# Third buffers for gathered rows and results, and a new order of gate/up, z, low parts and maxima within a slot

## The edit

Gathered rows and results get a third buffer each, in memory that the projection weights had; a row gather runs four slots ahead (three before), and a result's copy waits for the addition three slots back (two before). TensorE runs the twelve matmuls of gate/up without a break, then transposes z of the slot before into the bank of that slot's gate/up (before: between the two halves, into the bank of the down product). ScalarE makes a new expert's gate/up high parts and the tanh before z's copies. VectorE makes the gate/up low parts and the gating ahead of z's remainder and the down weights' low part; the maxima come behind the gate/up low parts, except in every fourth group, where they stay ahead, and in the first of the two slots beside group 5, where they come last and the down product comes ahead of z and the maxima's scores.

```diff
@@ -105,7 +105,11 @@
 
 
         wsplit = sb("wsplit", [P, 2, 2, WCOLS], F32R)
-        wqk_sb = sb("wqk_sb", [P, KD, (H + G) * HD], F32)
+        with nc.sbuf_tensor("wqk_sb", [P, KD, (H + G) * HD], F32) as wqk_sb:
+            pass
+        beside = sb("beside", [P, G * T // 2 + 2 * FI], F32)
+        third_in = sb("third_in", [P, D], F32)
+        third_out = sb("third_out", [P, D], F32)
         wo_sb = sb("wo_sb", [P, KD, D], F32)
         bo_sb = sb("bo_sb", [P, D], F32)
         ebias_sb = sb("ebias_sb", [P, NE], F32)
@@ -199,10 +203,12 @@
                      .rearrange("p (k t n) -> p k t n", k=TOPK, t=NT))
 
         q_packs = (q_pack[:, :, :], xT[:, :, :].rearrange("p k n -> p (k n)").bitcast(BF16).rearrange("p (h t) -> p h t", h=H))
-        k_packs = (k_pack[:, :, :], wqk_sb[:, :, :].rearrange("p k n -> p (k n)")[:, 0:G * T // 2].bitcast(BF16)
+        rows_in = (xg[:, 0, :], xg[:, 1, :], third_in[:, :])
+        rows_out = (ysb[:, 0, :], ysb[:, 1, :], third_out[:, :])
+        k_packs = (k_pack[:, :, :], beside[:, 0:G * T // 2].bitcast(BF16)
                    .rearrange("p (g t) -> p g t", g=G))
 
-        zf = (wqk_sb[:, :, :].rearrange("p k n -> p (k n)")[:, G * T // 2:G * T // 2 + 2 * FI]
+        zf = (beside[:, G * T // 2:G * T // 2 + 2 * FI]
               .rearrange("p (a k n) -> p a k n", a=2, k=FK))
         val = vg_sb[:, :, 0:G * HD].rearrange("p t (g d) -> p t g d", g=G)
         val_part = [v_pack[:, :, :, c * HD:(c + 1) * HD] for c in range(3)]
@@ -235,7 +241,7 @@
         we_in = [[sem(f"{part}_in{i}") for i in range(2)] for part in ("gu", "down")]
         base_in = [sem(f"base_in{i}") for i in range(2)]
         stored = [sem(f"stored{i}") for i in range(2)]
-        xg_in = [sem(f"xg_in{i}") for i in range(2)]
+        xg_in = [sem(f"xg_in{i}") for i in range(3)]
         y_out = [sem(f"y_out{i}") for i in range(2)]
         xn_stored = [sem(f"xn_stored{i}") for i in range(2)]
         parts_out = [sem(f"parts_out{i}") for i in range(2)]
@@ -273,6 +279,10 @@
         def col(c, h):
 
             return sm[:, c, HALF[h].start:HALF[h].stop]
+
+        def beside_down(b, g, j):
+
+            return j == BESIDE[g][0] and len(BESIDE[g]) == 2 and g % 4 != 3 and not (b and j == 0)
 
         def pack_half(eng, half, b):
 
@@ -479,12 +489,12 @@
 
                 return bass.IndirectOffsetOnAxis(ap=tab[:, s + 1, 0:1].bitcast(I32), axis=0)
 
-            def gather(s, par, free):
-                if free is not None:
-                    pool.wait_ge(xt_ps, free)
-
-                nc.gpsimd.indirect_dma_start(out=xg[:, par, :], out_offset=None, in_=xn_rows,
-                                             in_offset=rows_of(s)).then_inc(xg_in[par], 16)
+            def gather(s):
+                if s >= 3:
+                    pool.wait_ge(xt_ps, s - 2)
+
+                nc.gpsimd.indirect_dma_start(out=rows_in[s % 3], out_offset=None, in_=xn_rows,
+                                             in_offset=rows_of(s)).then_inc(xg_in[s % 3], 16)
 
             def add_rows(s):
 
@@ -493,7 +503,7 @@
                 pool.wait_ge(y_out[1 - par], 16 + (16 * ((s - 1) // 2 + 1) if s else 0))
                 if s > SPS and s % SPS in (1, 2):
                     pool.wait_ge(att_out, 32 * (s // SPS) + (0 if s % SPS == 1 else 16))
-                nc.gpsimd.indirect_dma_start(out=out, out_offset=rows_of(s), in_=ysb[:, par, :], in_offset=None,
+                nc.gpsimd.indirect_dma_start(out=out, out_offset=rows_of(s), in_=rows_out[s % 3], in_offset=None,
                                              compute_op=ALU.add).then_inc(y_out[par], 16)
 
             def add_attention(b, qt):
@@ -505,8 +515,8 @@
             def sequence(b, last):
                 for g in range(G):
                     for j in BESIDE[g]:
-                        if not (last and j + 3 >= SPS - 1):
-                            gather(SPS * b + (j + 3), 1 - j % 2, SPS * b + (j + 2))
+                        if SPS * b + j + 4 < NSLOT:
+                            gather(SPS * b + j + 4)
                         if b and j in (3, 4):
                             add_attention(b - 1, j - 3)
                         s = SPS * b + j
@@ -520,9 +530,8 @@
             pool.wait_ge(proj_ps, UNITS)
             pool.wait_ge(lo_done, UNITS)
             nc.gpsimd.memset(k_packs[1][QROWS:P], 1.0).then_inc(ones_next, 1)
-            gather(0, 0, None)
-            gather(1, 1, None)
-            gather(2, 0, 1)
+            for s in range(4):
+                gather(s)
             pool.wait_ge(ones_next, 1)
             pool.wait_ge(att_out, 16)
             for each in stored:
@@ -610,7 +619,7 @@
                 act.wait_ge(zt_ps, NT + s + 1)
                 if s >= 2:
                     act.wait_ge(zt_sb, NT + s - 1)
-                S(zf[:, par, :, :], bank(DN, FI).rearrange("p (k n) -> p k n", k=FK), ACT.Copy).then_inc(z_out, 1)
+                S(zf[:, par, :, :], bank(GUB[par], FI).rearrange("p (k n) -> p k n", k=FK), ACT.Copy).then_inc(z_out, 1)
                 act.wait_ge(z_out, s + 1)
                 S(zT[:, par, 0, :, :], zf[:, par, :, :], ACT.Copy).then_inc(zt_high, 1)
 
@@ -644,8 +653,9 @@
 
                 par = s % 2
                 act.wait_ge(dn_ps, NT + s + 1)
-                act.wait_ge(y_out[par], 16 + 16 * (s // 2))
-                S(ysb[:, par, :], bank(DN), ACT.Copy, scale=tab[:, s + 1, 1:2]).then_inc(y_sb, 1)
+                if s >= 3:
+                    act.wait_ge(y_out[1 - par], 16 + 16 * ((s - 3) // 2 + 1))
+                S(rows_out[s % 3], bank(DN), ACT.Copy, scale=tab[:, s + 1, 1:2]).then_inc(y_sb, 1)
 
 
             def minus_maxima(idx, half):
@@ -715,16 +725,19 @@
                             minus_maxima(2 * b + (g // 4 + 1), 1 - g // 4)
                         if s + 1 < NSLOT:
                             x_high(s + 1, 1 - par)
-                        if s:
-                            z_rows(s - 1)
                         if s + 1 < NSLOT:
                             gate_up_high(number)
                         if s < NSLOT:
                             tanh(NT + s, par)
                         ahead = number, first_in(s + 2) if s + 2 < NSLOT else None
+                        down_first = beside_down(b, g, j)
+                        if s >= 2 and down_first:
+                            y_evac(s - 2)
+                        if s:
+                            z_rows(s - 1)
                         if b and j == 0:
                             context_evac(b - 1, 0, PV)
-                        if s >= 2:
+                        if s >= 2 and not down_first:
                             y_evac(s - 2)
                         if b and j == 0:
                             context_evac(b - 1, 1, PV)
@@ -1083,16 +1096,21 @@
                             attention_out(b - 1, 1, PV)
                         if not first and g:
                             context(b, g - 1)
-                        if first and not (last and g >= 4):
+                        with_maxima = first and not (last and g >= 4)
+                        if with_maxima and g % 4 == 3:
                             maxima(G * b + (g + 4), (g + 4) % G)
+                        if s + 1 < NSLOT:
+                            gate_up_low(number)
+                        if with_maxima and g % 4 != 3 and not beside_down(b, g, j):
+                            maxima(G * b + (g + 4), (g + 4) % G)
+                        if s < NSLOT:
+                            gated(NT + s, j % 2)
                         if s:
                             z_rest(s - 1)
                         if 1 < s <= NSLOT:
                             down_low_of(before)
-                        if s + 1 < NSLOT:
-                            gate_up_low(number)
-                        if s < NSLOT:
-                            gated(NT + s, j % 2)
+                        if with_maxima and beside_down(b, g, j):
+                            maxima(G * b + (g + 4), (g + 4) % G)
                         if b and j == 1:
                             attention_out(b - 1, 0, PV)
                         ahead = here, number, first_in(s + 2) if s + 2 < NSLOT else None
@@ -1195,13 +1213,18 @@
             def gate_up(par, place):
                 split_product(bank(GU), lambda a, k: xgT[:, par, a, k, :], place, 0, KD).then_inc(gu_ps, 1)
 
-            def gate_up_half(par, place, half):
-                for k in range(KD // 2 * half, KD // 2 * (half + 1)):
-                    for a, w in ((0, 0), (0, 1), (1, 0)):
-                        last = MM(bank(GUB[par]), xgT[:, par, a, k, :], split_weights(place, w, k * 512),
-                                  start=k == 0 and a == w == 0, stop=k == KD - 1 and a == 1, skip_group_check=True)
-                if half:
-                    last.then_inc(gu_ps, 1)
+            def slot_gate_up(s, place, number):
+                pe.wait_ge(w_low[0], 2 * number)
+                pe.wait_ge(xt_sb, s + 1)
```

(48 more changed lines are left out.)

## The computation

```python
def reference(x, Wq, Wkv, Wo, bo, gate_w, bias, Wg, Wu, Wd, Sg, Su, Sd):   # x: 4 x 256 x 512
    xn = _layernorm(x, axis=-1)
    return x + attention(xn) + ffn(xn)

def attention(x):              # 32 query heads, 8 key/value groups, head size 16, causal
    q = jnp.dot(x, Wq)...; k, v = jnp.dot(x, Wkv)...
    scores = jnp.einsum('bhqd,bhkd->bhqk', q, k)
    scores = jnp.where(causal[None, None], -jnp.inf, scores)
    weights = jax.nn.softmax(scores * (1.0 / HD ** 0.5), axis=-1)
    ctx = jnp.einsum('bhqk,bhkd->bhqd', weights, v)
    return jnp.dot(ctx, Wo) + bo

def ffn(x):                    # 16 experts, top 4, inner size 256, and one shared expert
    scores = jax.nn.sigmoid(x @ gate_w.T) + bias
    topk_w, topk_idx = jax.lax.top_k(scores, TOPK)
    topk_w = topk_w / (jnp.sum(topk_w, axis=-1, keepdims=True) + 1e-20)
    cw = jnp.sum(jax.nn.one_hot(topk_idx, E) * topk_w[..., None], axis=1)
    z = jax.nn.silu(jnp.einsum('th,eih->eti', x, Wg)) * jnp.einsum('th,eih->eti', x, Wu)
    out = jnp.einsum('eti,ehi->th', z * cw.T[:, :, None], Wd)
    return out + jax.nn.silu(x @ Sg.T) * (x @ Su.T) @ Sd.T
```

## Where the time went without the edit

| what | before |
|---|---|
| time, median of 3 runs (lowest to highest) | 522.34 us (519.04 to 522.38) |
| profiled execution, its own time | 523.3 us |
| span of the profile | 521.6 us |
| TensorE matmul busy | 460.2 us (88%) |
| VectorE busy | 362.2 us (69%) |
| ScalarE busy | 282.7 us (54%) |
| GpSimd busy | 195.0 us (37%) |
| mean granted TensorE clock | 0.962 of full speed |
| TensorE busy in 160 to 240, 240 to 320, 320 to 400, 400 to 480 us | 75.30, 71.73, 71.02, 77.98 us of 80 |

### Its profile

One profiled execution on the slowest core, in us unless ns is written; L12 is line 12 of the kernel. 1 busy time (PEld: TensorE's weight loads), 2 busy tenths in 40 slices (PEclk: granted clock), 3 DMA queues, 4 the chain that ended last, 5 costly groups with the idle time before them and its releaser, 6 DMA issues.

```text
span 521.6 us, 9748 instructions
## 1 busy us (share of the span) xinstructions
PE 460.2 (88%) x3074; PEld 344.7 (66%) x3074; DVE 362.2 (69%) x624; ACT 282.7 (54%) x435; POOL 195.0 (37%) x159
## 2 busy tenths in 40 slices
PE   5998999967999989899889889997879999999870
PEld 5777788745767767567657666765557767767630
DVE  7588965665887787748797976597758736965510
ACT  2832423444676577355777565576646537676610
POOL 2121778320344452333224254433443444344321
PEclk9999999998999998899997999999979999999895
DMA  6926746769747438866678858658654433543342
GB/s 262 398 56 157 169 163 201 244 192 164 242 84 186 91 58 268 197 152 104 147 214 238 243 122 182 182 97 240 146 119 82 85 53 69 83 83 62 44 59 40
DMA packets 31878, 77.92 MB, mean 149 GB/s; under 512 B 4049, under 2 KB 11729, under 8 KB 28913
## 3 DMA queue, kind: packets, MB, share of 16 engines
q0 software_dynamic: 11856, 27.27, 28.7%
q1 hardware_dynamic: 18864, 45.92, 28.7%
q10 hardware_dynamic: 1104, 4.06, 3.5%
HBM read 54.04 MB, written 23.07 MB: 148 GB/s over the span
## 4 chain that ended last, share of the span: by engine, by line
PE 45%; DMA 34%; DVE 7%; issue 6%; ACT 4%; POOL 1%; ACTq 0%; DVEq 0%; SPq 0%; POOLq 0%
DMA out<-ysb,tab 23%; PE psum L1201 13%; PE psum L1191 11%; DMA out<-xn 5%; DMA xg<-xn_rows,tab 4%; PE psum L1154 3%; PE psum L1343 3%; PE psum L1221 2%; DVE wsplit L999 2%; PE psum L1242 2%; PE psum L1226 2%; PE psum L1209 1%; PE psum L1331 1%; PE psum L1308 1%; PE psum L1138 1%
## 5 line engine op out<-in xcount | busy, mean ns | idle before, releaser
L1201 PE MATMUL psum<-wsplit,xgT 128*128 x564 | 162.0, 427 | 19.8 <-DVE wsplit L999 19.8
L496 POOL DMA_INDIRECT out<-ysb,tab x47 | 84.8, 1805 | 202.0 <-ACT ysb L648 106.5
L1201 PEld LDWEIGHTS psum<-wsplit,xgT 128*128 128x128 f32 x564 | 105.1, 199 | 40.4 <-issue 22.6
L1191 PE MATMUL psum<-wsplit,zT 128*128 (+1 forms) x330 | 91.3, 413 | 8.2 <-issue 4.6
L486 POOL DMA_INDIRECT xg<-xn_rows,tab x47 | 60.4, 1285 | 43.2 <-PE psum L1242 24.2
L1191 PEld LDWEIGHTS psum<-wsplit,zT 128*128 128x128 f32 x330 | 60.2, 192 | 24.2 <-issue 13.0
L648 ACT ACTIVATE ysb<-psum,tab 128x512 f32<-128x512 f32 x47 | 32.3, 686 | 79.1 <-PE psum L1191 62.4
L984 DVE TENSOR_REDUCE negm<-psum 128x4 f32<-128x512 f32 x64 | 59.4, 954 | 21.0 <-PE psum L1226 20.9
L1052 DVE TENSOR_TENSOR plo<-xn,phi 128x1536 f16<-128x1536 f32 x32 | 56.3, 1758 | 15.4 <-ACT phi L701 13.6
L994 DVE TENSOR_TENSOR xgT<-psum,xgT 128x512 fp32r<-128x512 f32 x47 | 32.3, 688 | 46.2 <-ACT xgT L619 45.6
L695 ACT ACTIVATE xn<-psum 128x1536 f32<-128x1536 f32 x32 | 46.3, 1446 | 21.5 <-PE psum L1316 14.4
(11 more groups left out here) (189 smaller groups left out, 717.1 us busy)
## 6 DMA issues: line engine op xcount, KB each, us to landing
wraw<-wexp SPq DMA_DIRECT2D x17, 1024.0 KB, 7.1
wraw<-wexp SPq DMA_DIRECT2D x17, 512.0 KB, 3.7
q_parts<-stage SPq DMA_DIRECT2D x16, 192.0 KB
xn<-x SPq DMA_DIRECT2D x4, 512.0 KB, 4.9
xn_rows<-xn SPq DMA_DIRECT2D x8, 256.0 KB, 9.7
ctxs<-x SPq DMA_DIRECT2D x8, 256.0 KB, 4.5
out<-ysb SPq DMA_DIRECT2D x8, 256.0 KB, 3.3
out<-xn POOLq DMA_DIRECT2D x8, 256.0 KB, 4.1
```

Of the source, the lines that this page charges most:

```text
L496: nc.gpsimd.indirect_dma_start(out=out, out_offset=rows_of(s), in_=ysb[:, par, :], in_offset=None, compute_op=ALU.add).then_inc(y_out[par] ...
L1191: last = MM(dst, lhs(a, k), split_weights(place, w, c), start=m == 0, stop=m == len(products) - 1)
L1201: last = MM(bank(GUB[par]), xgT[:, par, a, k, :], split_weights(place, w, k * 512), start=k == 0 and a == w == 0, stop=k == KD - 1 and a = ...
```

## A guess before measuring

TensorE was taken to bound the kernel from about 155 to 495 us, so gain could come only from its waits: 522.3 - 11 (low parts) - 4 (rows) + 4 (later maxima) = 511.3 us; forecast 511.5 us, range 503 to 521 us.

## On the chip

The kernel now needs 3.6% less time.

| what | before | after |
|---|---|---|
| time, median of 4 runs (lowest to highest) | 520.79 us (519.04 to 522.38) | 503.30 us (501.86 to 504.71) |
| span of the profile | 521.6 us | 502.9 us |
| mean granted TensorE clock of the profile | 0.962 | 0.964 |
| gathered rows of slot 3 transposed, of slot 46 transposed | 126.9, 478.3 us | 126.6, 459.7 us |

Both were timed side by side here, which gives before a fourth run. The ratio is 0.9635 (95% interval 0.9584 to 0.9686): faster by 3.65%. The two profiles start the slots together and end 43.3 and 43.2 us behind slot 46. So 18.3 of the 18.7 us come from between slot 3 and slot 46.

A forecast was written before the change was run, and what follows sets the result against it.

The forecast's parts named there:

- The series of additions: GpSimd's result additions, about 5.5 us each, set the last 70 us; earlier delivery by TensorE moves the end.
- waits for an expert's low parts: TensorE's ten waits for gate/up low parts, 15.3 us between 170 and 500 us; about 11 us taken back.
- late rows: TensorE's four waits for gathered rows, 5.3 us; gathering a slot earlier takes back about 4 us.
- gave back 4: Scores wait for later maxima at about six of fifteen expert changes, some 0.7 us each: 4 us lost.
- z behind gate/up costs TensorE nothing: In TensorE's slot order, z after gate/up costs 0 us, since z is needed only a slot later.
- The strongest way to a slower end: Loaded VectorE delays scores 2.4 us at most expert changes, additions hold the end: 528 us; slower by over 1% 0.08.

## Looking back

### Why the prediction was right in direction and too small

**Direction and place: right.** TensorE bounds the slots, its matmul counts are unchanged, and its waits shrank. The kernel went from 520.79 to 503.30 us, where 511.5 had been forecast. The gain lies between slot 3 and slot 46 (351.3 us before, 333.0 after), and the end moved with it: in both profiles 43 us follow slot 46. The series of additions was said to set the last 70 us and to let the end move all the same. The end moved; in the chain after, only the last two additions, from 480 us on, are left of the series.

**The net of the waits: right as a sum, less so in its terms.** The forecast took back 11 us from waits for an expert's low parts and 4 from late rows, and gave back 4: net 11. Between slot 3 and slot 46 the waits went from 25.2 to 13.8 us, net 11.4. The low parts gave 7.8 (16.4 to 8.7), not 11. Late rows gave all of their 5.2, not 4. Waits that were new or grew took back 4.8, of which 3.4 us are scores that waited for the maxima or for the DMAs that move them, where 4 had been forecast. And 3.2 us had been left out: before, the down product waited five times for ScalarE to copy z out of the bank that it writes; with z in the gate/up bank this wait is gone.

**The failed step: a wait was priced at its length.** The sum subtracted waits from the time and nothing else, 11 us net. The stretch shrank by 18.3: what the sum lacked most is the clock, which it put at nothing without a reason; 2.4 us that are neither wait nor clock come next. The matmuls behind a wait often ran at the lower clock: before, behind a wait of 3.07 us the next twelve took 5.8 us instead of 3.0, at a granted clock of 0.52. In the stretch, by half of the time that TensorE was busy at it, the lower clock took 9.6 us before and 5.1 after: 4.5 us more gain. In the profiles of before and after, every stretch at the lower clock between these slots began during a wait or at most 2 us behind one of 1.8 us or more; not each such wait had one. The Trainium skill, page "TensorE: Matmul & The Clock Gate", section "HAM oscillation — how this bites in real kernels", describes a kernel whose waits for operands, some 3 to 5 us for a DMA, send TensorE back to 1.2 GHz so that the next matmuls start slow. The traces here agree in that, with six matmuls at 2.92 us behind the wait against 1.64 us elsewhere, but not in the length: waits of 1.9 to 3.2 us were enough, six of the seven for VectorE.

A run that added waits alone bears this out in part. With about 1 us more work on VectorE for each new expert the waits grew by 14.1 us and the stretch by 17.8, of which the clock took 1.8 and 1.9 are not explained. So the price beyond the wait is shown, and its size is not fixed. Over the profiles of all eight kernels the clock took more where the waits were longer, but unevenly: 5.1 us beside waits of 13.8, 3.1 and 3.2 beside 19.3 and 23.4, 20.8 beside 54.1. The mean granted clocks of the runs say the same: 0.964 to 0.974 in four runs after, 0.953 to 0.974 in eleven runs before (two more, over 528 us, left out). By their means, times the spans, about 2.5 us of the whole gain is clock; the lower clock outside the slots is in this too.

**"z behind gate/up costs TensorE nothing": true with VectorE's new order, and understated.** What is neither wait nor clock fell by 2.4 us (316.5 to 314.1). It is 316.5 and 317.0 us in the two kernels that break gate/up in halves, and 314.1 to 314.9 in five of the six that don't (316.0 in the sixth). What in the broken gate/up costs this was not tried. Waits 11.4, clock 4.5 and this 2.4 make the 18.3 us.

**The strongest way to a slower end did not come.** It had the scores wait 2.4 us for late maxima at most changes of expert. The scores waited for VectorE's maxima twice, 1.5 us in all, and three times, 1.9 us, for the DMAs behind them.

**The main cause.** The new order within a slot, with the larger share, and the third buffers took waits from TensorE, 25.2 to 13.8 us between slot 3 and slot 46, and with them time at the lower clock. With the order alone the kernel took 511.94 us and with the buffers alone 515.76, beside 523.31 for the kernel before on the same chip, ratios 0.9776 and 0.9861; their product is 0.9640, and both together gave 0.9635. Within the order, what matters most is that VectorE makes z's remainder and the down low part behind the gate/up low parts. Put ahead of them they took the kernel to 555.36 us, since VectorE then stood still 65.7 us for ScalarE's copy of z. With the maxima put first it took 510.87 us, about 7 us above the kernel after. With all of VectorE's old order it took 531.23 us, slower than before the change: with gate/up in one run z is copied 5.1 us behind a slot's row transposes instead of 3.5, so VectorE must not wait for it first. The forecast had treated these as separate moves. TensorE's and ScalarE's new orders were not run apart from each other, so their shares stay open.

### What to carry to other kernels

On an engine that serves another, put what the next step needs first and what waits for the current step's end last. When one engine's order moves, move the order of those that wait for it, or the change turns round. Price a wait of TensorE at its length and ask what clock the matmuls behind it ran at; here the lower clock added some 4.5 us of gain to 11.4 us of waits in one pair of profiles, and about 2.5 us by the mean clocks of the runs. And read the waits put down to "issue" too: five of them, 3.2 us, were a shared bank, held by an engine that was issuing a DMA.

### What was not expected of the hardware

The lower clock follows short waits: behind one of 2.49 us (at 209.4 us of the kernel before) and of 3.07 us the granted clock was 0.55 and 0.52 for 3.4 and 6.8 us. Its cost is half of the time only where TensorE is busy: with 1 us more on VectorE, 6.8 us at 0.50 held only 3.7 us of matmuls. Why some waits of that length have no such stretch behind them was not tried and stays open; with the third buffers alone one of 2.49 us had none.
